# Features-first x with normalisation rows spread by DMA, and three head steps of the schedule moved, in an attention and routing kernel

### What does this kernel compute?

```python
# x, ctx: (32, 256, 512) float32; 16 heads of 32; 32 experts, hidden 2048, top 8
def _layernorm(x, axis=-1, eps=1e-05):
    m = jnp.mean(x, axis=axis, keepdims=True)
    v = jnp.var(x, axis=axis, keepdims=True)
    return (x - m) / jnp.sqrt(v + eps)

def xattn(q, k, v):                      # q = layernorm(x), k = v = ctx_1024
    qh, kh, vh = (split_heads(a @ W + bias) for a, W, bias in ...)
    scores = jnp.einsum('bhqd,bhkd->bhqk', qh, kh) / jnp.sqrt(jnp.float32(dk))
    attn = jax.nn.softmax(scores, axis=-1)
    ctx = jnp.einsum('bhqk,bhkd->bhqd', attn, vh)
    return ctx.transpose(0, 2, 1, 3).reshape(B, T, D_MODEL) @ Wo + bo

def ffn(x, gate_w, gate_b, w1, w2):      # x is normalised
    probs = jax.nn.softmax(jnp.einsum('bsd,ed->bse', x, gate_w) + gate_b, axis=-2)
    vals, idx = top 8 tokens of each expert
    merged = jnp.einsum('bked,bke->bed', tok, vals)
    h = gelu(concatenate([merged, ones]) @ w1);  o = concatenate([h, ones]) @ w2
    out = zeros_like(x), to which o * vals is added at the tokens idx
    return out

x = x + jnp.tanh(g_xattn[0]) * xattn(_layernorm(x), ctx_1024, ctx_1024)
x = x + jnp.tanh(g_ffn[0]) * ffn(_layernorm(x))
```

### Which lines change?

x now comes twice: once with features on the partitions (`xf`), to be projected, and once with tokens on the partitions (`x_nat`, in the place of the context), from which VectorE takes the sums. Mean and inverse deviation of every token are written to DRAM as two contiguous rows and read back spread over all partitions (`rows`, which shares its place with the routing's `lg` and `pickedT`). VectorE subtracts and multiplies by them in place (steps 8 and 10), ScalarE copies the high half (step 11) and VectorE makes the low half (step 14). TensorE's turns of x are gone. The context's high half is one copy of ScalarE at step 5, its low halves are VectorE's at steps 6 and 7. The last step of the second norm moves from head step 11 to 12; the routing's turn moves from step 3 to the end of step 2, its merged product from step 4 to the end of step 3.

```diff
...
     merged_at = 8 * two
     biases_at = merged_at + NG * KC * P
     xt = sh.over("xt", merged_at, [P, TT, D])
+    xf_raw = xt[:].rearrange("p t n -> p (t n)").rearrange("p (k t) -> p k t", k=KC)
     xT = sh.over("xT", merged_at + TT * D, [P, 2, KC, T], F32R)
     ct = sh.over("ct", biases_at, [P, KC, T])
+    x_nat = ct[:].rearrange("p k t -> p (k t)").rearrange("p (t n) -> p t n", t=TT)
     cT = sh.over("cT", biases_at + TT * D, [P, 2, KC, T], F32R)
     v = sh.over("v", biases_at + TT * D + 2 * KC * T, [P, 2, TT, D])
...
     x2T_own = sb("x2T", [P, GB - 1, KC, T])
     end_at = nc.sbuf_base // 32 * 32
     x2T_last = sh.over("x2T_last", merged_at + (NG - 2) * KC * P, [P, KC, T])
+    x_one = x2T_own[:, 1, :, :].rearrange("p k t -> p (k t)").rearrange("p (t n) -> p t n", t=TT)
     x2T = [x2T_own[:, qq, :, :] for qq in range(GB - 1)] + [x2T_last]
-    lg = sb("lg", [P, T])
+    rows = sb("rows", [P, 2, T])
+    lg = rows[:, 0, :]
+    pickedT = rows[:, 1, :].rearrange("p (a t) -> p a t", a=TT)
     picked = sb("picked", [P, T])
-    pickedT = sb("pickedT", [P, TT, P])
     merged = rden[:].rearrange("p q h d -> p (q h d)")
     mergedT = sh.m_raw[:, NG - 1, :, :, :].rearrange("p k a e -> p k (a e)")
     top8 = sb("top8", [P, TOP])
...
         def step(b, g, k):
             prep = has(b, -1, B - 1)
+            ahead = has(b, -1, B - 2)
+            if ahead:
+                after(sp, xT_lo, 2 * (b + 2))
+                sp.dma_start(xf_raw, xf[b + 2]).then_inc(xf_in, 16)
+            if has(b, 0, B - 1):
+                after(sp, n1_sum, min(2 * (b + 3), 2 * B))
+                sp.dma_start(ct[:], ctx[b + 1]).then_inc(c_in, 16)
+            if ahead:
+                after(sp, n1_step, 4 * (b + 3))
+                after(sp, rows_in, 16 * (b + 1))
+                for j in range(2):
+                    sp.dma_start(rows_dram[j].rearrange("t p -> p t"), ln1[:, 12 + j:12 + 2 * TT:2],
+                                 allow_slow_non_contiguous=True).then_inc(rows_out, 16)
             if prep:
                 after(sp, q_lo, 2 * (b + 2))
-                for j in range(2):
-                    after(sp, score, H * b + 4 * j + 4)
-                    fill_stack(j, q_stack, 0, (0, 1, 0, 1), q_in[j])
+                after(sp, score, H * b + 4)
+                fill_stack(0, q_stack, 0, (0, 1, 0, 1), q_in[0])
+            if ahead:
+                after(sp, rows_out, 32 * (b + 2))
+                after(sp, r_m, g if k else g - 1)
+                sp.dma_start(rows[:].rearrange("p a t -> p (a t)"),
+                             rows_dram.rearrange("(a j) t p -> a (j t p)", a=1).broadcast_to([P, 2 * T])).then_inc(rows_in, 16)
+            if prep:
+                after(sp, score, H * b + 8)
+                fill_stack(1, q_stack, 0, (0, 1, 0, 1), q_in[1])
             if isinstance(b, int) and b == B - 2:
                 sp.wait_ge(q_mm, 2 * B)
                 pieces_to(0, 1)
-            if has(b, -2, B - 2):
+            if has(b, -1, B - 3):
                 after(sp, cT_lo, 2 * (b + 2))
-                sp.dma_start(ct[:], ctx[b + 2]).then_inc(c_in, 16)
+                sp.dma_start(x_nat, x[b + 3]).then_inc(x_in, 16)
             if prep:
                 after(sp, score, H * b + 12)
                 fill_stack(2, q_stack, 0, (0, 1, 0, 1), q_in[2])
-            if has(b, -2, B - 3):
-                after(sp, xT_mm, 2 * (b + 3))
-                load(xt, x[b + 3], x_in)
             if prep:
                 after(sp, k_hi, 2 * (b + 2))
                 fill_stack(0, k_stack, 2, (0, 0, 1, 1), k_in[0], (0, 1))
...
         load(ct, ctx[0], c_in)
         sp.dma_start(raw[1], wk).then_inc(load_w[1], 16)
         sp.dma_start(raw[2], wv).then_inc(load_w[2], 16)
+        sp.dma_start(x_one, x[1]).then_inc(x_one_in, 16)
         sp.dma_start(bo_row, bo.rearrange("(a n) -> a n", a=1)).then_inc(bo_in, 16)
         sp.dma_start(raw[3], wo).then_inc(load_w[3], 16)
-        sp.wait_ge(xT_mm, 2)
-        load(xt, x[1], x_in)
         run_batches(sp, step)
         sp.wait_ge(v_mm, 2 * B)
...
                                             A[i][:, T * c:T * c + T], ACT.Identity, bias=bias)
             last.then_inc(done, 1)
+        def high_half_ctx(n):
+
+            after(act, c_in, 16 * (n + 1))
+            after(act, v_mm, 2 * n)
+            copy(cT[:, 0, :, :].rearrange("p k t -> p (k t)"), ct[:].rearrange("p k t -> p (k t)")).then_inc(cT_hi, 2)
+
+        def high_half_x(n):
+
+            after(act, n1_out, 2 * (n + 1))
+            after(act, q_mm, 2 * n)
+            copy(xT[:, 0, :, :].rearrange("p k t -> p (k t)"),
+                 xf_raw.rearrange("p k t -> p (k t)")).then_inc(xT_hi, 2)
+
         def take_v(b, i, par):
             after(act, v_mm, 2 * b + i + 1)
             after(act, pv, 4 * (b - 1))
...
                 if s == 1 and fin:
                     scale(b - 1, 1)
-                if s == 3 and routing:
+                if s == 2 and routing:
                     after(act, r_t, g)
-                    copy(pickedT[:].rearrange("p a t -> p (a t)"), M[:, 0:TT * P]).then_inc(r_tout, 1)
+                    copy(pickedT.rearrange("p a t -> p (a t)"), M[:, 0:TT * P]).then_inc(r_tout, 1)
                 if s == 4 and routing:
                     after(act, r_m, g)
                     copy(merged, M[:, :]).then_inc(r_mout, 1)
...
                     after(act, r_mt, g)
                     after(act, m_out, 16 * (g - 1))
                     copy(mergedT[:].rearrange("p a t -> p (a t)"), M[:, :]).then_inc(r_mtout, 1)
+                if s == 5 and has(b, 0, B - 1):
+                    high_half_ctx(b + 1)
                 if s == 9 and attn:
                     scale(b, 0)
+                if s == 11 and ahead:
+                    high_half_x(b + 2)
                 if s in (13, 14) and fin:
                     i = s - 13
                     after(act, lg_mm, g if k else g - 1)
...
             nc.vector.tensor_tensor(dst[:, 1, 2 * i:2 * i + 2, :].rearrange("p a t -> p (a t)"), M[:, :],
                                     dst[:, 0, 2 * i:2 * i + 2, :].rearrange("p a t -> p (a t)"),
                                     ALU.subtract).then_inc(lo, 1)
+
+        def low_half_ctx(n, i):
+
+            after(dve, cT_hi, 2 * n + 2)
+            after(dve, v_mm, 2 * n)
+            nc.vector.tensor_tensor(cT[:, 1, 2 * i:2 * i + 2, :], ct[:, 2 * i:2 * i + 2, :], cT[:, 0, 2 * i:2 * i + 2, :],
+                                    ALU.subtract).then_inc(cT_lo, 1)
+
+        def spread_row(j):
+
+            return rows[:, j, :].unsqueeze(1).broadcast_to([P, 2, T])
+
+        def chunk(i):
+
+            return xf_raw[:, 2 * i:2 * i + 2, :]
+
+        def centre(n, i):
+
+            after(dve, xf_in, 16 * n)
+            after(dve, rows_in, 16 * n)
+            nc.vector.tensor_tensor(chunk(i), chunk(i), spread_row(0), ALU.subtract).then_inc(centred, 1)
+
+        def stretch(n, i):
+
+            after(dve, centred, 2 * n)
+            nc.vector.tensor_tensor(chunk(i), chunk(i), spread_row(1), ALU.mult).then_inc(n1_out, 1)
+
+        def low_half_x(n, i):
+
+            after(dve, xT_hi, 2 * n + 2)
+            after(dve, q_mm, 2 * n)
+            nc.vector.tensor_tensor(xT[:, 1, 2 * i:2 * i + 2, :], xf_raw[:, 2 * i:2 * i + 2, :],
+                                    xT[:, 0, 2 * i:2 * i + 2, :], ALU.subtract).then_inc(xT_lo, 1)
         def low_half_qk(b, i, kind):
             hi, lo = ((q_hi, q_lo), (k_hi, k_lo))[kind]
...
                 if s in (6, 8) and fin and (s, k) != (6, 1):
                     add_residual(b - 1, q, (s - 6) // 2)
-                if s in (2, 6) and prep:
+                if s in (6, 7) and has(b, 0, B - 1):
+                    low_half_ctx(b + 1, s - 6)
+                if s in (2, 6) and b == -1:
                     after(dve, v_mm, 2 * (b + 1))
                     after(dve, c_in, 16 * (b + 2))
                     split_ctx(b + 1, (s - 2) // 4)
                 if s == 6 and k == 1 and fin:
                     add_residual(b - 1, q, 0)
-                if s in (10, 12) and ahead:
-                    after(dve, q_mm, 2 * (b + 2))
-                    both_halves(b + 2, (s - 10) // 2, xT, xT_mm, xT_hi, xT_lo)
+                if s in (8, 10) and ahead:
+                    centre(b + 2, (s - 8) // 2)
+                if s == 10 and ahead:
+                    for i in range(2):
+                        stretch(b + 2, i)
+                if s == 14 and ahead:
+                    for i in range(2):
+                        low_half_x(b + 2, i)
                 if s == 0 and fin:
                     invert(b - 1, 1)
...
                         after(dve, turned, H * B)
                         norm_apply(b - 1, x2[:, q, :, :], ln2, n2_step, n2_out, x2_end)
                 if s in (0, 1) and ahead:
-                    after(dve, x_in, 16 * (b + 3))
-                    norm_sums(b + 2, s, xt, ln1, n1_sum, n1_mom)
+                    if b == -1:
```

(76 more changed lines are left out.)

### What does the profiler show before the change?

How to read it: one execution, slowest core, us unless ns; L and a number is a source line. 1 busy time by engine, 2 the same in 40 slices (tenths; PEclk the granted TensorE clock), 3 DMA queues, 4 the chain that set the end, 5 groups by cost and what they waited for, 6 DMA issues and landing times.

```text
span 2132.9 us, 38516 instructions
## 1 busy us (share of the span) xinstructions
PE 1841.1 (86%) x13626; PEld 1307.1 (61%) x13626; DVE 1232.3 (58%) x2501; ACT 961.5 (45%) x3069; POOL 148.4 (7%) x196
## 2 busy tenths in 40 slices
PE   6999999999999999999999999967766667667654
PEld 5788888888878888888888888732111111111123
DVE  5788888788878878888888878641000000000025
ACT  3667666666666666766666666630000000000000
POOL 0010011010010010001001101000000000000000
PEclk9999999999999999999999999989788888888865
DMA  7466566555556656656655655779999999999999
GB/s 218 114 165 158 133 152 170 145 151 146 153 150 155 152 151 151 150 138 168 156 135 148 167 149 145 228 283 419 430 426 425 432 426 422 428 430 422 428 342 391
DMA packets 102488, 519.93 MB, mean 244 GB/s; under 512 B 23005, under 2 KB 23261, under 8 KB 78366
## 3 DMA queue, kind: packets, MB, share of 16 engines
q1 hardware_dynamic: 85772, 459.70, 66.0%
q0 software_dynamic: 11856, 40.38, 5.6%
q10 hardware_dynamic: 4698, 17.76, 2.1%
HBM read 344.99 MB, written 38.40 MB: 180 GB/s over the span
## 4 chain that ended last, share of the span: by engine, by line
PE 59%; DMA 23%; DVE 11%; issue 4%; ACT 2%; SPq 1%; DVEq 0%; POOL 0%; ACTq 0%
DMA ring<-L_ffn_w_in 22%; PE A L729 14%; PE A L738 14%; PE TP L778 8%; PE O L790 5%; PE S L768 5%; PE A L1082 4%; PE M L721 3%; DVE xr L1051 2%; DVE negmax L599 2%; PE M L748 1%; SPq L106 1%; DVE pT L612 1%; PE M L816 1%; PE A L1085 1%
## 5 line engine op out<-in xcount | busy, mean ns | idle before, releaser
L395 ACT ACTIVATE pr<-S,negmax 128x256 f32<-128x256 f32 x1024 | 478.5, 473 | 445.3 <-DVE negmax L599 433.9
L599 DVE TENSOR_REDUCE negmax<-S 128x2 f32<-128x512 f32 x512 | 351.7, 687 | 189.9 <-PE S L768 186.4
L778 PE MATMUL TP<-ident,pr 128*128 128x128 f32 x2048 | 307.6, 273 | 1.1 <-ACT pr L395 1.0
L1082 PE MATMUL A<-ring,hT 128*32 128x512 f32 x1024 | 176.2, 851 | 109.4 <-DMA ring<-L_ffn_w_in 107.0
L778 PEld LDWEIGHTS TP<-ident,pr 128*128 128x128 f32 x2048 | 237.3, 140 | 1.9 <-ACT pr L395 1.2
L729 PE MATMUL A<-xT,w_q 128*128 128x256 f32 x1536 | 218.2, 293 | 3.8 <-DVE w_q L689 3.8
L729 PE MATMUL A<-cT,w_k 128*128 128x256 f32 x1536 | 216.0, 291 | 4.3 <-DVE cT L544 3.0
L768 PE MATMUL S<-k_stack,q_stack 128*128 128x256 f32 x1024 | 210.7, 287 | 9.3 <-issue 3.9
L738 PE MATMUL A<-w_o,oT 128*128 128x512 f32 x768 | 210.6, 409 | 0.7 <-DVE oT L590 0.6
L738 PE MATMUL A<-w_v,cT 128*128 128x512 f32 x768 | 208.4, 407 | 0.0
L729 PEld LDWEIGHTS A<-xT,w_q 128*128 128x128 f32 x1536 | 194.9, 194 | 16.5 <-issue 12.4
(11 more groups left out here) (137 smaller groups left out, 2102.4 us busy)
## 6 DMA issues: line engine op xcount, KB each, us to landing
ring<-L_ffn_w_in SPq DMA_DIRECT2D x136, 1024.0 KB, 27.4
ring<-L_ffn_w_in SPq DMA_DIRECT2D x30, 4096.0 KB, 34.6
q_stack<-qk SPq DMA_DIRECT2D x512, 128.0 KB, 2.3
k_stack<-qk SPq DMA_DIRECT2D x512, 128.0 KB, 2.4
xt<-x_in SPq DMA_DIRECT2D x32, 512.0 KB, 3.6
ct<-ctx_in SPq DMA_DIRECT2D x32, 512.0 KB, 3.8
x<-x_in POOLq DMA_DIRECT2D x32, 512.0 KB, 4.9
x_scratch<-x POOLq DMA_DIRECT2D x32, 512.0 KB, 3.4
```

What stands on the lines that cost most here:

```text
L395: last = nc.scalar.activation(pr[:, s % 2, q, :], S[s % 2][:, T * q:T * q + T], ACT.Exp, bias=negmax[:, s % 2, q:q + 1], accum_out=den[:, ...
L599: nc.vector.reduce_max(negmax[:, s % 2, :], S[s % 2][:, :].rearrange("p (q t) -> p q t", q=TT), axis=AX.X, negate=True).then_inc(maxed, 1)
L778: last = turn(TP[hh % 2][:, T * kt + P * qt:T * kt + P * qt + P], pr[:, hh % 2, qt, P * kt:P * kt + P], ident[:])
L1082: last = mm(OP[n][B * c:B * c + B, :], hT[:, n, s, B * c:B * c + B], ring[:, PER * n + KC + c, D * s:D * s + D], start=(s == 0), stop=(s = ...
```

### How long did it take before?

| what | before |
|---|---|
| time, median of 3 runs | 2132.05 us (2129.45 to 2134.32) |
| the profiled execution, its own time | 2134.71 us |
| its span | 2132.9 us |
| PE busy | 1841.1 us (86%) |
| PE weight loads busy | 1307.1 us (61%) |
| DVE busy | 1232.3 us (58%) |
| ACT busy | 961.5 us (45%) |
| mean granted TensorE clock | 0.929 |
| chain of waits, by engine | PE 59%, DMA 23%, DVE 11%, issue 4%, ACT 2% |

### What was expected?

The prediction took TensorE to bound the attention stage: 2132 less 39 us for the turns plus 5 us given back is 2098, and part of the norm wait brings it to 2096 us, range 2081 to 2120.

### Did it help?

Slower: a run takes 5.9% more time than it did.

The changed kernel took 2259.64 us (median of 4 runs, 2252.99 to 2262.23) against 2133.19 us for the kernel before in the same comparison: ratio 1.0589, 95% interval 1.057 to 1.0608. It is slower by 126 us; 2096 us was predicted.

What follows compares the result with a forecast made beforehand.

Steps and rivals of the forecast that it cites:

- TensorE bounds the attention stage: Attention stage: TensorE sets the pace, busy 196.80 and 197.19 of 200 us at granted clock 1.00, VectorE about 165.
- The eight turns of x a batch: TensorE in attention: dropping these turns saves 1.26 us a batch, 39 us in all over 31 of 32 batches.
- The moved steps: Head step 11: TensorE's 11.1 us wait for the second norm shrinks a little, taking the sum from 2098 to 2096 us.
- a charge of 5: Given back: 3 us for the start, 2 us for conflicts around head steps 10 to 13.
- VectorE level: VectorE, each batch: new row operations and low halves cost 4.2 to 5.0 us against some 4.8 before; it loses a wait.
- ScalarE off the path: ScalarE gets two copies of 1024 elements, about 1.2 us each, which don't set the pace.
- The round trip hidden except at the start: Rows' way through DRAM: not hidden only at the start, within the 3 us given back there.
- strongest way to a slower time: Rows land after head step 8, VectorE stops at centring, TensorE starves: 2.7 us in 31 batches, 83 us, 2176 us; slower 0.12.

### Why was the prediction wrong?

The main cause of the measured outcome: the two row writes of each batch (the means and inverse deviations of its 256 tokens) are 512 packets of 4 bytes. They complete late and delay the transfers issued close behind them, so the rows, read back spread over all partitions, reach VectorE later than its place for them in head step 8. VectorE stands, and TensorE with it. With the same number of bytes written as four packets of 512 bytes, and every wait kept, the kernel took 2095.79 us against 2259.64 us: 164 us for the form of these writes. About half goes through the row load's wait for their completion (2176.65 us with the load reading other numbers and not waiting), half through the delay of the load and its neighbours (2094.65 us with the writes left out as well). Why the small packets complete so late, and whether their number or their size counts, is not shown.

Point by point:

- TensorE bounds the attention stage: right. With the large packets, where nothing starved it, it was busy 199 of 200 us at a granted clock of 1.00, and the time fell with the work taken from it.
- The eight turns of x a batch are worth 39 us: not wrong in kind. The moved steps alone, in the kernel before, gave 9 us (2123.06 against 2132.29), and the changed kernel with large packets another 27 to 29 us (2095.79 against 2133.66 us for the kernel before on its chip), where 39 less a charge of 5 was forecast. So the turns' gain came with some 10 to 12 us of costs, not 5, and the moves, to which the sum gave 2 us, made up for it. That the forecast 2096 us stands beside 2095.79 owes something to these two errors cancelling: luck.
- VectorE level, ScalarE off the path: right. VectorE was busy 167.00 and 166.18 of 200 us with the large packets, against 165.57 and 165.02 before. The six row and low-half operations of x took 682 to 733 ns each, within the bounds of 692 and 827 but for 10 ns, and ScalarE's copies 1055 and 1100 ns against 1200 forecast.
- The round trip hidden except at the start, charged as part of 3 us: this is the step that failed. The completion of the 4-byte packets and what it holds up stood in the sum at nothing, and the trace of before had no row for it. It cost 164 us, 5.3 us on average for each of the 31 batches. The trace of the changed kernel shows what a price by bytes hides. Packets in two neighbouring stretches, 856 to 857 us and 857 to 858 us, after the writes were issued at 854.5 us, and then the issue of the row load:

```profile
DMA packets 517, 0.03 MB, mean 35 GB/s; under 512 B 509, under 2 KB 509, under 8 KB 517
```

```profile
DMA packets 0, 0.00 MB, mean 0 GB/s; under 512 B 0, under 2 KB 0, under 8 KB 0
```

```profile
862.21 0.34 SPq L285 DMA_DIRECT2D rows<-rows_scratch  x1
```

  All small packets had been moved by 857 us, and the load, whose last wait by the profile is the one for them, went out at 862.2 us. Their share of DMA time is small (0.7% of the 16 engines' time from 600 to 1200 us, read where they had ScalarE's queue to themselves); their completion takes long. The Trainium skill says in "DMA: Bandwidth & Descriptors", section "Anatomy of one DMA — SWDGE (gpsimd) path", of transfers that GpSimd issues, that the semaphore update has to wait until the write is confirmed, and that this "can cause a surprisingly long delay especially when the write target is HBM". These writes stand on SyncE's queue, and there the trace agrees in kind: 5 us between the last packet and the load.
- The prediction's strongest way to a slower time named this very chain, the row load landing after step 8 and TensorE starving, at 2176 us with a chance of 0.12. Its mechanism held and its size was too small. I charged one head step, 2.7 us a batch, where 5.3 us were lost; VectorE's wait alone was 4.6 us (60.2 us over 13). And it left out the clock. In the changed kernel the granted clock is 1.00 until TensorE stalls, falls to 0.50 in the stall or within about 1 us of its end and stays there for some us of work. Stretches of 3 us around one stall of TensorE, from 909.3 to 912.6 us (length, busy us of TensorE, its weight loads, VectorE, ScalarE and GpSimd, then granted clock, DMA share, GB/s):

```profile
908.00:911.00 3.00, 1.33 (x12) 1.09 (x10) 0.37 (x1) 0.00 (x0) 0.24 (x1) 1.00 1.00 238
911.00:914.00 3.00, 1.38 (x16) 0.68 (x16) 2.85 (x7) 1.51 (x5) 0.00 (x0) 0.58 1.01 401
914.00:917.00 3.00, 3.00 (x19) 2.51 (x12) 1.98 (x4) 2.62 (x9) 0.91 (x1) 0.50 0.39 152
917.00:920.00 3.00, 3.00 (x22) 3.00 (x22) 2.12 (x5) 1.32 (x5) 1.59 (x2) 0.78 0.31 71
920.00:923.00 3.00, 3.00 (x21) 2.71 (x20) 2.79 (x9) 2.46 (x8) 0.00 (x0) 1.00 0.47 104
```

  TensorE does its next work at 1.2 instead of 2.4 GHz behind 11 of the 13 stalls from 600 to 1200 us; behind the two shortest, of about 1.2 and 2.4 us, the clock stayed at 1.00. In these 600 us TensorE was idle 52 us in the changed kernel and 3 us with large packets, and some 60 us passed at the lower clock, 48 of them with TensorE busy, which is about 24 us lost. An estimate from the idle time and the granted clock of each of these 600 us: two thirds of the loss are idle time and one third is the clock, together 73 us, which agrees with the batches, 47.1 us apart against 41.4 us with large packets.
- The moved steps (the second norm's last step, the routing's turn and its product): forecast as shrinking TensorE's wait for the second norm a little. Alone in the kernel before they gave 9 us; the forecast was too small here, and the routing's steps had no term at all.

The kernel with large packets leaves one thing open: its rows carry constants, since true statistics lie one number to a partition. A kernel that computes everything and writes the rows in large packets (turned first, for instance) wasn't tried, nor was a later centring that doesn't crowd VectorE.

### What carries over to other kernels?

A DRAM destination that is contiguous doesn't make a contiguous write: one number from each of 128 partitions is 128 packets, and what counted here is when they complete and what lands behind them, not the DMA share that they show. Before a dependence is routed through such a write, time its completion alone in that place, or lay the source out so that a packet is a long run. And where an in-order engine waits on a transfer in the middle of a full schedule, price the stall at the idle time plus the lower clock after it.

### What did the runs show of the hardware?

- 512 packets of 4 bytes to DRAM were moved in about 1.2 us (855.6 to 856.8 us), but the load that waited for their completion went out 7.7 us after their issue (854.5 to 862.2 us), and that was the shortest of 13 batches, 11.4 us the longest (1130.7 to 1142.1 us). As four packets of 512 bytes the completion was already there 4.7 us after issue (879.18 to 883.89 us), when the queue came to the load.
- They delay transfers issued close behind them: 512 KB of x to the place of the context landed in 8.1 us (median) in the changed kernel, 6.7 us without the load's wait, 4.1 us with large packets; GpSimd's reload of x, on a queue of its own, in 8.3 against 5.2 us. The features-first x and the context, issued ahead of the writes, landed in 3.9 and 4.6 us with either form.
- Issued from ScalarE's queue, with the row load not waiting for them, the 4-byte writes held up SyncE's loads just as well (9.2 us for x, 2216.56 us in all). The Trainium skill states, in "DMA: Bandwidth & Descriptors", section "Issuing engines are not separate DMA queues", that DMAs of all issuing engines run on the same 16 DMA engines and interleave; the run agrees.
- In a stall of TensorE of 3.3 us (909.3 to 912.6 us) the granted clock fell from 1.00 to 0.50 at about 911.5 us and rose again at about 918.3 us, 5.7 us into the next work.
